# Graph network with attention on one core: the two exponentials of a third-pass group stand side by side on ScalarE

### What does this kernel compute?

```python
x = x + _L0_gnn_ref(_layernorm(x), src, dst, edge_weight, ...)      # sum over edges
x = x + _L0_ffn_ref(_layernorm(x)[None], ...)[0]                    # mixture of 8 experts
x = x + _L1_gnn_ref(_layernorm(x), W, b, gamma, beta, edge_index)   # 3 graph convolutions
x = x + _L1_ffn_ref(_layernorm(x)[None], ...)[0]                    # slice attention

# a convolution layer (three of them)
h = x @ W[i]
h = segment_sum(h[row] * norm[:, None], col, num_segments=n) + b[i]
mu, var = mean(h), mean((h - mean(h)) ** 2)
x = relu((h - mu) * rsqrt(var + LN_EPS) * gamma[i] + beta[i])

# slice attention, its first half
slice_weights = softmax((x_mid @ W_slice + b_slice) / temp, axis=-1)   # 8 heads x 64 slices per node
slice_norm  = slice_weights.sum(axis=2)
slice_token = einsum('bhnc,bhng->bhgc', fx_mid, slice_weights)
```

### Which lines change?

In the third pass ScalarE's two exponentials of a group move from offsets 26 and 32 to 31 and 32. VectorE's sums, reciprocals and products of the first tile move from 29 and on to 33 and on; those of the second stay at 35 and on. TensorE's transposes and slice sums (`node_weights`) move from 29 and 35 to 33 and 37, and ScalarE's copies and the stores of the turned weights follow them. No operation is added or left out.

```diff
-    TURNS, LOGITS, WEIGHTS = 12, 14, 29
+    TURNS, LOGITS, WEIGHTS = 12, 14, (33, 37)
-    SOFTMAX, SUMMED, NEXT = 24, 29, 6
+    SOFTMAX, EXPS, SUMMED, NEXT = 24, (31, 32), (33, 35), 6
...
 # stores (SyncE)
-                        if l == LAYERS and s == at + WEIGHTS + 10:
+                        if l == LAYERS and s == at + WEIGHTS[1] + 6:
                             weights(k)
...
 # TensorE
-                        if s == at + WEIGHTS + NEXT * u:
+                        if s == at + WEIGHTS[u]:
                             node_weights(k, u)
...
 # ScalarE
-                        if s == at + SOFTMAX + 2 + NEXT * u:
+                        if s == at + EXPS[u]:
                             exponentials(k, u)
-                        if s == at + WEIGHTS + 8 + NEXT * u:
+                        if s == at + WEIGHTS[u] + 8:
                             turned_weights(k, u)
...
 # VectorE
-                        softmax(k, x, u - NEXT * x)
+                        softmax(k, x, u)
...
-                if u == SOFTMAX:
+                if u == SOFTMAX + NEXT * x:
...
-                elif u == SUMMED:
+                elif u == SUMMED[x]:
                     v.wait_ge(e["s_exp"], o + 1)
                     v.tensor_reduce(red[:, x, 1, :], heads(zs), AX.X, ALU.add).then_inc(e["s_sum"], 1)
-                elif u == SUMMED + 1:
+                elif u == SUMMED[x] + 1:
...
-                elif u == SUMMED + 2:
+                elif u == SUMMED[x] + 2:
...
-                elif u == SUMMED + 3:
+                elif u == SUMMED[x] + 3:
```

More of the change, by code:

```diff
@@ L2895, in weighed_by @@
     def weighed_by(s):
-        return sum(1 for _, n, at in LAST_OF for u in range(n) if at + WEIGHTS + NEXT * u <= s)
+        return sum(1 for _, n, at in LAST_OF for u in range(n) if at + WEIGHTS[u] <= s)
     def un_of(k, u):
@@ L3046, in _ @@
             for k, (_, _, at) in enumerate(LAST_OF):
-                if at + WEIGHTS + 10 >= ET:
+                if at + WEIGHTS[1] + 6 >= ET:
                     weights(k)
@@ L3165, in node_weights @@
                 pe.wait_ge(e["s_swt"], o)
-                pe.wait_ge(e["s_ut"], turned_by(LAST_OF[k][2] + WEIGHTS + NEXT * u))
+                pe.wait_ge(e["s_ut"], turned_by(LAST_OF[k][2] + WEIGHTS[u]))
                 for a in range(PAIRS):
@@ L3211, in _ @@
                             products(l, k)
-            for s in range(FLUSH, ET + WEIGHTS + 10):
+            for s in range(FLUSH, ET + WEIGHTS[1] + 5):
                 sliced(s)
@@ L3304, in turned_weights @@
                 act.activation(e["stage"][o % 2], pU[:, :], ACT.Copy).then_inc(e["s_swt"], 1)
-            for s in range(NARROW.TD, ET + WEIGHTS + 18):
+            for s in range(NARROW.TD, ET + WEIGHTS[1] + 12):
                 for k, (_, n, at) in enumerate(LAST_OF):
@@ L3505, in softmax @@
                 zs, sw, red = e["zs"][:, x, :], e["sw"][x], e["red"]
-                if u == SOFTMAX:
+                if u == SOFTMAX + NEXT * x:
                     v.wait_ge(e["s_L"], o + 1)
                     v.tensor_tensor(zs, pL[:, :], e["bc"][:, :], ALU.add).then_inc(e["s_z"], 1)
-                elif u == SOFTMAX + 1:
+                elif u == SOFTMAX + NEXT * x + 1:
                     v.wait_ge(e["s_z"], o + 2)
                     v.tensor_reduce(red[:, x, 0, :], heads(zs), AX.X, ALU.max).then_inc(e["s_max"], 1)
-                elif u == SOFTMAX + 2:
+                elif u == SOFTMAX + NEXT * x + 2:
                     v.wait_ge(e["s_max"], o + 1)
                     v.tensor_tensor(heads(zs), heads(zs), per_head(red[:, x, 0, :]), ALU.subtract).then_inc(e["s_sub"], 1)
-                elif u == SUMMED:
+                elif u == SUMMED[x]:
                     v.wait_ge(e["s_exp"], o + 1)
                     v.tensor_reduce(red[:, x, 1, :], heads(zs), AX.X, ALU.add).then_inc(e["s_sum"], 1)
-                elif u == SUMMED + 1:
+                elif u == SUMMED[x] + 1:
                     v.wait_ge(e["s_sum"], o + 1)
@@ L3558, in _ @@
                 v.wait_ge(r["s_add"], 2 * (EG + earlier(l + 1)[1]))
-                for s in range(ET + 2, ET + 2 + (28 if l < LAYERS else SUMMED + 10)):
+                for s in range(ET + 2, ET + 2 + (28 if l < LAYERS else SUMMED[1] + 4)):
                     for k, (_, _, at) in enumerate(p.GROUPS):
```

### What does the profiler show before the change?

One profiled execution on the slowest core, in us unless ns is written; L12 is line 12 of the kernel. 1 busy time (PEld: TensorE's weight loads), 2 busy tenths in 40 slices (PEclk: granted clock), 3 DMA queues, 4 the chain that ended last, 5 costly groups with the idle time before them and its releaser, 6 DMA issues. The chain is left out here.

```text
span 3758.3 us, 47562 instructions
## 1 busy us (share of the span) xinstructions
PE 3146.7 (84%) x15077; PEld 2451.4 (65%) x15077; DVE 1790.9 (48%) x5390; ACT 1524.2 (41%) x2911; POOL 2522.8 (67%) x2590
## 2 busy tenths in 40 slices
PE   2676677676759999999967999979999789999769
PEld 1555455554548888888855777757777466666548
DVE  6666667544471111111164434443334457777763
ACT  4433333333342222222254555445555446666410
POOL 6777777777765666666666777657777577666600
PEclk6887887788779999999988999989999899999979
DMA  8444444444324666666575555545555455555443
GB/s 241 140 141 128 138 130 128 139 131 139 111 78 155 202 202 222 198 203 203 191 248 165 167 168 163 172 130 165 166 172 170 144 163 166 163 164 162 136 167 116
DMA packets 396974, 609.37 MB, mean 162 GB/s; under 512 B 81647, under 2 KB 295318, under 8 KB 395942
## 3 DMA queue, kind: packets, MB, share of 16 engines
q0 software_dynamic: 115808, 279.40, 26.3%
q1 hardware_dynamic: 274182, 317.02, 26.1%
q10 hardware_dynamic: 6720, 9.74, 0.8%
HBM read 509.58 MB, written 96.33 MB: 161 GB/s over the span
## 5 line engine op out<-in xcount | busy, mean ns | idle before, releaser
L3061 POOL DMA_INDIRECT rows_h<-table,step_src x1138 | 1115.1, 980 | 467.5 <-issue 348.3
L3103 PE MATMUL bank_g<-rows_hl,counts_h 128*128 128x512 f32 x3773 | 1008.5, 413 | 17.1 <-ACT counts_h L3262 17.1
L992 POOL DMA_INDIRECT rows_r<-table,step_src x762 | 736.4, 966 | 233.2 <-issue 223.8
L3103 PEld LDWEIGHTS bank_g<-rows_hl,counts_h 128*128 128x128 f32 x3773 | 712.6, 190 | 195.2 <-ACT counts_h L3262 21.5
L1026 PE MATMUL bank_r<-rows_r,hots_r 128*128 128x257 f32 x1564 | 522.9, 489 | 310.5 <-ACT rows_r L1011 285.0
L1026 PEld LDWEIGHTS bank_r<-rows_r,hots_r 128*128 128x128 f32 x1564 | 359.3, 242 | 447.4 <-ACT rows_r L1011 358.7
L3262 ACT ACTIVATE counts_h<-piece_h 128x896 fp32r<-128x896 uint8 x539 | 506.0, 948 | 323.4 <-PE bank_g L3103 319.6
L1011 ACT ACTIVATE rows_r<-rows_r,step_w 128x256 f32<-128x256 f32 x762 | 332.0, 498 | 514.8 <-DMA rows_r<-table,step_src 514.8
L1976 POOL DMA_INDIRECT kept_A<-one_d,place_d x424 | 415.6, 980 | 132.0 <-issue 127.3
L2057 ACT ACTIVATE h_e<-pH_e,prm_e 128x256 f32<-128x256 f32 (+1 forms) x456 | 183.4, 453 | 584.0 <-PE pH_e L2080 584.0
L1039 DVE TENSOR_SCALAR hots_r<-lane,step_dst 128x128 f32<-128x128 f32 x782 | 204.5, 302 | 367.7 <-PE bank_r L1026 367.2
(11 more groups left out here) (404 smaller groups left out, 3875.4 us busy)
## 6 DMA issues: line engine op xcount, KB each, us to landing
w_e<-in_L_ffn_W SPq DMA_DIRECT2D x114, 1024.0 KB
piece_h<-kept_A SPq DMA_DIRECT2D x539, 112.0 KB
kept_A<-zero_r SPq DMA_DIRECT2D x189, 112.0 KB
rows_h<-table,step_src POOLq DMA_INDIRECT x1138
table<-ACC SPq DMA_DIRECT2D x51, 256.0 KB
kept_sw<-vec_g SPq DMA_DIRECT2D x49, 256.0 KB, 2.6
rows_r<-table,step_src POOLq DMA_INDIRECT x762, 2.8
b_e<-in_L_ffn_b SPq DMA_DIRECT2D x57, 128.0 KB
```

What stands on the lines that cost most here:

```text
L992: nc.gpsimd.indirect_dma_start(out=r["rows"][:, row_of(k), 0:D], out_offset=None, in_=r["table"][:, :], in_offset=bass.IndirectOffsetOnAxi ...
L3061: nc.gpsimd.indirect_dma_start(out=d["rows"][:, x, :], out_offset=None, in_=tables[l - 1][:, :], in_offset=bass.IndirectOffsetOnAxis(ap=c[ ...
L3103: mm = pe.matmul(sums, d["counts"][:, n % CV, x % PC, :], both.both(t), start=(x == 0 and i >= RINGED[l]), stop=(x == NT - 1))
```

### How long did it take before?

| | |
|---|---|
| median of 3 runs | 3759.23 us (3751.74 to 3759.91) |
| profiled execution, its own time | 3760.01 us |
| its span | 3758.3 us |
| busy: TensorE, GpSimd, VectorE, ScalarE | 3146.7, 2522.8, 1790.9, 1524.2 us |
| mean granted TensorE clock | 0.908 of full speed |
| third pass: first and last exponential on ScalarE | 3055.1 and 3621.1 us |
| last dense matmul of the third pass | 3520.0 us |

### Did it help?

New time over old: 0.9928, so faster.

The kernel after takes 3729.99 us (median of six runs, 3728.82 to 3737.52) against 3759.4 us before: the ratio is 0.9928, 95% interval 0.9919 to 0.9938, so 0.7% faster. The forecast was 3748 us with 3736 to 3760; the kernel is faster than that range.

A forecast was written before the change was run, and what follows sets the result against it. TensorE was taken to bound the steady part, and the chain through all engines in list order the stretch from 3520 us. Gains of 4 + 7 = 11 us gave 3748 us, range 3736 to 3760 us.

The forecast's parts named there:

- the steady part: Third pass while TensorE is the bound: faster ScalarE can give TensorE's 8.5 us wait for converted counts, 4 us counted.
- Some 45 table loads or 58 us of ScalarE time go: ScalarE's list in the third pass: about 48 of 93 loads left, 1.28 us each, most of the saving off the path.
- The gain as one of table loads alone: Third pass: the change was claimed to save table loads on ScalarE, for 11 us in all.
- The later sums and slice weights: Very last tile of the third pass: its later sums and weights cost under 1 us, included in the 7 us.
- the rival: First tile's later sums and slice weights crowd the logits, TensorE waits at 24 groups, about 3770 us; chance of slower 0.07.
- 7 us behind the last dense matmul: From 3520 us: TensorE waits for turned rows 10.2 and most of 10.1 us; 7 us of gain, some 4 behind gathers.

### Why was the prediction right in direction and counted too little?

The main cause: in the steady part of the third pass TensorE waited for ScalarE, whose list held the conversions of counts up behind the exponentials. The change shortens that hold in two ways, by halving the table loads (93 to 47) and by taking the first tile's sums on VectorE from in front of the second tile's subtraction, for which the second exponential waits. Before, 14.3 of 17.3 us of TensorE's stall ended behind a group's second exponential that had waited 2.6 to 4.2 us for that subtraction; with the order of sums and slice weights alone changed and every load kept, 4.3 of 7.3 us were left there. The waits of TensorE's weight loads for ScalarE fell from 17.3 to 3.3 us between 3060 and 3500 us, and the pass's dense matmuls took 517.6 us where they took 532.5. That is 14.9 of the 29.6 us between the two profiles; 10.4 us lie between the last dense matmul and the copy of the slice sums, and 4.3 us in parts that weren't changed. The forecast was a gain of 11 us, 4 in the steady part and 7 behind it.

- **Some 45 table loads or 58 us of ScalarE time go.** Right: 46 loads of 1.283 us, 59.0 us. The Trainium skill, *ScalarE: Activation LUTs*, section "Table sets: the hidden batching unit", says to put calls of one table set together, exponentials with exponentials and roots with roots; the counts here agree. Its section "What ACT_TABLE_LOAD costs" gives 1283 ns for the load, which this trace shows to the digit, and a drain of some 1380 ns beside it, which it doesn't: before one load, ScalarE's conversions end at 3138.74 us (start 3136.85, 1.89 long), the load starts at 3138.76 and takes 1.28, and the exponential starts at 3140.06.
- **In the steady part of the pass, faster ScalarE can give only TensorE's wait for converted counts, 8.5 us, and 4 of it were counted.** This is the step that failed: the steady part gave 14.9 us. It failed in two ways, by the row that it was sized from and by leaving out the order on VectorE as a source of gain. The row of the matmuls gave half of the stall, and half of that row was taken. TensorE's stall stood nearly in full in the rows of its weight loads, which bring the counts and the turned rows into the engine: 11.5 us for counts and 5.8 us for turned rows. Across seven kernels the change of these rows gives the change of the dense matmuls within about 3 us (before to after: 14.0 and 14.9 us).
- **The gain as one of table loads alone.** Incomplete. With every third-pass load but one taken away and the old order kept, the kernel took 3744.71 us, and the dense matmuls gave 6.9 us. With the first exponential back at its old offset, and so all 93 loads, but the new order of sums and slice weights, it took 3742.25 us and the dense matmuls gave 9.6 us. Both together, without the exponentials side by side, took 3733.13 us, about as the change does. With the new order kept and two loads and an extra root put between the exponentials it took 3748.55 us, and the dense matmuls gave nothing.
- **The later sums and slice weights, counted as a cost of under 1 us at the last tile, and in the rival as the way to a slower kernel.** Half right, and it depends on the engine. What the last tile paid was not measured. Slice weights later on TensorE alone made the kernel slower, 3766.78 us against 3757.16 of the kernel before beside it, as VectorE's product then waited 28.9 us for TensorE where it had waited 14.7. With VectorE's sums moved as well it took 3742.25 us. Moving the sums beside the slice weights is no cost but a gain, 21.8 us of the dense matmuls.
- **7 us behind the last dense matmul.** 10.4 us, so the direction holds and the size is low. But the waits that it was read from, TensorE's for turned rows, did not fall: behind the last dense matmul they were 17.4 us before (10.2 and 7.2) and are 19.0 after, now all at the logits. That this term came near is thus in part luck. In single profiles the part up to the last gather shrank by 3.1 to 5.5 us wherever TensorE's slice weights stood later, and by 1.0 us where only the loads were gone; the part behind the last gather shrank by 3.7 us or more wherever VectorE's sums were later and the exponentials adjacent, or the loads gone, and by 1.6 us or less otherwise. How much of it each dependency makes was not tried, and the cause of this part stays open.

### What carries over to other kernels?

On an engine that works off one list, an operation that waits for another engine holds up everything behind it, so what stands in front of the operation it waits for, on the other engine, counts as much as its own cost; look for work that can go behind a hand-over. A 2% idle share in a bound engine is still a gain when the stretch is 500 us long. Read a TensorE stall from its weight loads as well as from its matmuls, as the stationary operand's wait shows there.

### What did the runs show of the hardware?

In the kernel before, each of the pass's 93 table loads took 1.283 us and started 0.01 to 0.03 us after the operation before it. The operation behind it, in the 45 cases in which it waited for no other engine, started 0.01 to 0.04 us after the load's end, so no further time shows at a switch. Replacing the pass's roots by the identity with a bias took 92 of 93 loads away, as the exponentials, the copies and the identity all ran under one table.
